# Product of the probabilities between the halves of the next x product; output one tile later; x cast ahead of the probabilities

## The diff under test

TensorE issues the product of the probabilities of t - 1 behind the first two chunks of half 0 of t instead of ahead of half 0. DVE writes the output of t - 2 between the maxima and the inverse of t, instead of the output of t - 1 at the end of the step; the first residual sum of t - 1 goes behind the inverse. ACT casts x of t + 2 ahead of the probabilities of t instead of behind the variance. The signal at the end of an x product follows from the last chunk of the call.

```diff
@@ ACT step
                 if real(t):
                     exponents(t, k)
+                if real(t + 2):
+                    x_hi(t + 2, k + 2)
+                if real(t):
                     probabilities(t, k)
                 if real(t - 1):
                     variance(t - 1, k - 1)
-                if real(t + 2):
-                    x_hi(t + 2, k + 2)
@@ x_product
-                if c == KC - 1:
+                if chunks[-1] == KC - 1:
                     mm.then_inc(s_ready if h == 1 else x_done, 1)
@@ PE step
                     x_product(t, k, 1, range(1, KC))
+                    x_product(t, k, 0, range(0, KC // 2))
                 if real(t - 1):
                     p_product(t - 1, k - 1)
                 if real(t):
-                    x_product(t, k, 0, range(KC))
+                    x_product(t, k, 0, range(KC // 2, KC))
@@ DVE step
                 if real(t):
                     maxima(t, k)
-                if real(t - 1):
-                    x1_rows(t - 1, k - 1)
+                if real(t - 2):
+                    output(t - 2, k - 2)
                 if real(t):
                     inverse(t, k)
                 if real(t - 1):
+                    x1_rows(t - 1, k - 1)
                     x1_mean(t - 1, k - 1)
...
                 if real(t):
                     p_lo(t, k)
-                if real(t - 1):
+                else:
                     output(t - 1, k - 1)
```

## What the kernel has to compute

```python
# x: (4, 2048, 512); ctx: (4, 77, 512); all float32
s = einsum('bsd,bvd->bsv', layernorm(x), ctx)
x = x + tanh(g_xattn) * einsum('bsv,bvd->bsd', softmax(s), ctx)
w = W + up_aux @ (lora_up @ (lora_down @ down_aux))
x = x + tanh(g_ffn) * (layernorm(x) @ w.T + b)
```

## Baseline

| quantity | before |
|---|---|
| time, median of 3 runs (lowest to highest) | 330.93 us (330.9 to 331.8) |
| the profiled execution: time, span | 329.33 us, 327.3 us |
| granted TensorE clock, share of full speed | 0.994 |
| PE busy | 305.4 us (93%), 2072 instructions |
| DVE, ACT, POOL busy | 225.5 (69%), 184.7 (56%), 223.5 us (68%) |
| one output, DVE (L652), mean | 735 ns |
| one variance, ACT (L386), mean | 709 ns |
| one cast of x, ACT (L357), mean | 616 ns |
| the 4 transposes of the context (L455), in one batch | 0.43 us |

### Its profile

One profiled execution on the slowest core, in us unless ns is written; L12 is line 12 of the kernel. 1 busy time (PEld: TensorE's weight loads), 2 busy tenths in 40 slices (PEclk: granted clock), 3 DMA queues, 4 the chain that ended last, 5 costly groups with the idle time before them and its releaser, 6 DMA issues.

```text
span 327.3 us, 6478 instructions
## 1 busy us (share of the span) xinstructions
PE 305.4 (93%) x2072; PEld 282.6 (86%) x2072; DVE 225.5 (69%) x745; ACT 184.7 (56%) x546; POOL 223.5 (68%) x271
## 2 busy tenths in 40 slices
PE   4787999999999999999999999999999999999991
PEld 0566999978889999988889999988798999999991
DVE  3684677777387777686667777767477776777754
ACT  1673665555565566745466655555456656665552
POOL 3136777676567788757477777776657887777762
PEclk9999999999999999999999999999999999999997
DMA  7946354345387655555097765553278864444112
GB/s 208 414 170 177 113 190 186 156 151 193 111 255 243 223 196 192 192 194 193 33 268 251 252 226 192 194 182 105 102 252 246 240 252 151 179 173 156 68 53 77
DMA packets 17755, 60.60 MB, mean 185 GB/s; under 512 B 2360, under 2 KB 2360, under 8 KB 17722
## 3 DMA queue, kind: packets, MB, share of 16 engines
q1 hardware_dynamic: 17074, 59.26, 52.9%
q10 hardware_dynamic: 648, 0.95, 0.9%
HBM read 35.84 MB, written 16.78 MB: 161 GB/s over the span
## 4 chain that ended last, share of the span: by engine, by line
PE 82%; ACT 5%; DVE 4%; DMA 4%; issue 3%; SPq 1%; POOLq 0%; POOL 0%; DVEq 0%; ACTq 0%
PE y_ps L480 57%; PE a_ps L503 10%; PE y_ps L508 8%; PE c_ps L470 3%; DMA w_rows<-in_w 3%; PE y_ps L488 2%; ACT squares L386 2%; DVE x L614 1%; DMA stacks<-v_lo 1%; DVE v_lo L560 1%; ACT xT L357 1%; SPq L220 1%; PE a_ps L470 1%; PE y_ps L537 1%; PE y_ps L546 1%
## 5 line engine op out<-in xcount | busy, mean ns | idle before, releaser
L480 PE MATMUL y_ps<-wc,xT 128*128 128x334 f32 (+1 forms) x1536 | 228.5, 302 | 0.0
L480 PEld LDWEIGHTS y_ps<-wc,xT 128*128 128x128 f32 x1536 | 210.0, 189 | 1.8
L292 POOL TENSOR_TENSOR x_bias<-x,bias_g 128x512 f32<-128x512 f32 x63 | 81.3, 1291 | 74.3 <-DVE x L614 74.3
L280 POOL TENSOR_TENSOR xT<-xt_raw,xT 128x512 fp32r<-128x512 f32 x64 | 82.8, 1293 | 10.2 <-ACT xT L357 10.2
L372 ACT ACTIVATE expd<-y_ps,neg_max,rs 128x77 f32<-128x77 f32 x64 | 26.7, 418 | 99.2 <-DVE neg_max L604 99.2
L635 DVE TENSOR_TENSOR pT<-y_ps,pT 13x128 fp32r<-13x128 f32 x64 | 18.6, 291 | 77.6 <-ACT pT L363 77.6
L503 PE MATMUL a_ps<-stacks,pT 109*128 109x512 f32 (+1 forms) x128 | 42.1, 410 | 8.8 <-issue 4.7
L303 POOL TENSOR_TENSOR rs<-stat_eps,half_neg 128x2 f32<-128x2 f32 (+1 forms) x67 | 46.2, 689 | 5.2
L652 DVE SCALAR_TENSOR_TENSOR o_sb<-y_ps,rs,x_bias 128x512 f32<-128x512 f32 x64 | 47.0, 735 | 2.0 <-POOL rs L303 1.2
L386 ACT ACTIVATE squares<-x,x_nmean 128x512 f32<-128x512 f32 x64 | 45.4, 709 | 2.1 <-DVE x_nmean L622 2.1
L614 DVE SCALAR_TENSOR_TENSOR x<-a_ps,x_sb 128x512 f32<-128x512 f32 x64 | 43.6, 681 | 2.8 <-PE a_ps L503 2.3
(11 more groups left out here) (64 smaller groups left out, 178.8 us busy)
## 6 DMA issues: line engine op xcount, KB each, us to landing
xt_raw<-in_xt SPq DMA_DIRECT2D x32, 512.0 KB, 5.7
x_sb<-in_x SPq DMA_DIRECT2D x32, 512.0 KB, 5.0
out<-o_sb SPq DMA_DIRECT2D x31, 512.0 KB, 3.1
stacks<-v_hi SPq DMA_DIRECT2D x8, 308.0 KB
stacks<-v_hi SPq DMA_DIRECT2D x8, 256.0 KB
stacks<-v_lo SPq DMA_DIRECT2D x8, 256.0 KB
w_rows<-in_w ACTq DMA_DIRECT2D x1, 512.0 KB, 5.1
w_rows<-in_w SPq DMA_DIRECT2D x1, 512.0 KB, 8.3
```

Source lines behind the costliest of these rows:

```text
L280: pool.tensor_tensor(xT[:, k % TRING, 1, :, :], xt_raw[:, k % XRING // UNIT, k % UNIT, :, :], xT[:, k % TRING, 0, :, :].bitcast(F32), ALU. ...
L292: pool.tensor_tensor(x1_bias[:, q, :], x1[:, j, :], bias_g[:, :], ALU.add).then_inc(x1b_ready, 1)
L480: mm = pe.matmul(y_half(k, h)[:, 0:n], xT[:, k % TRING, part, c, :], wc[:, c, w, h * H:h * H + n], start=(c == 0 and part == 0 and w == 0) ...
```

## Measured

New time over old: 0.9635, so faster.

The changed kernel takes 319.01 us (median of 4 runs, 316.7 to 320.9), the kernel before in the same comparison 331.3 us: a ratio of 0.9635 with a 95% interval of 0.9598 to 0.9671. The profiled execution, the fastest of the four, took 316.71 us with a span of 314.9 us, against 329.33 and 327.3 us.

A forecast was written before the change was run, and what follows sets the result against it. TensorE was taken to bound most tiles, standing only in context tiles behind a DVE and ACT loop. The sum: 330.9 - 10.9 + 1.5 left over + 0.7 drain = 322.2, say 322 us, range 318.5 to 327.

The forecast's parts named there:

- an ordinary tile is bound by TensorE: Undisturbed tiles: 4.32 us from one start of half 0 to the next; the change removes nothing from that.
- the move of the output as the core: DVE: the 0.73 us output leaves the DVE and ACT loop for time in which DVE would wait for the exponents.
- the cast as a help: ACT: the wait for the inverse is hidden behind the 0.62 us cast of x.
- six matmuls of room: TensorE: the product of the probabilities may start six matmuls later, about 0.75 us.
- 10.9 us in which TensorE stands: Three batches with context work: TensorE stands about 3.6 us in each; 9 to 10 of the 10.9 us expected back.
- 0.7 us behind the last tile: Drain: the first residual sum and the variance come later, adding some 0.7 us (one variance).
- The 1.5: Context tiles: 1.5 us of TensorE's standing time counted as left over after the change.
- the 3.6 counted: 16 tiles with context work: 76.14 us, less tiles, extra context product and context transposes, leaves about 3.6 us per batch.
- The way to slower: Cast and output delay the transpose in every tile; 0.25 us in 64 tiles adds 16 us, about 336 us; slower 0.05.

## Review

### Why the prediction was right, and where it was off

The prediction was 322 us, in a range of 318.5 to 327, with faster at 0.9. Measured are 319.0 us against 331.3.

**What bounds the kernel.** The prediction said that an ordinary tile is bound by TensorE and gains nothing, and that all of the gain lies in the tiles in which the other engines also prepare the context of the next batch; 16 tiles, a whole batch, took 76.1 us where TensorE's work is about 72.5. That held: after the change an ordinary tile takes 4.33 us as before, and 16 tiles take 72.3 us. A kernel with the old order, but with DVE's context work of the later batches cut to 8 of 512 columns, took 324.2 us; so this work, as it met the old order, cost about half of the excess by itself.

**The main cause of the gain** is that a loop over DVE and ACT became shorter: low parts of the probabilities, output, maxima, exponents, probabilities, variance, cast of x, copies, and low parts again. Before, a tile with a context piece of 0.95 us took 5.22 us from one variance to the next, and no matmul stood in that chain; without the piece that is about 4.27 us, nearly as long as a tile of TensorE (4.33 us), so each context piece lengthened the tile. After, the loop goes through the maxima, the output, the residual sum, the variance and the copies, with the cast done meanwhile: from the maxima at 138.43 us to those at 142.42 us it takes 3.99 us with a context piece in it that holds the maxima back by 0.39, so about 3.6 without. Both moves did what the prediction said of them: the output (138.84 to 139.59 us) runs while ACT takes the exponents (138.91 to 139.42), and the probabilities follow the cast without a wait for the inverse. The number that shows the cause: DVE's and ACT's parts of the change together, with the product in its old place, gave 322.9 us and 73.0 us for 16 tiles, against 76.1 before and 72.3 with the whole change.

**The parts need one another**, which the prediction did not say. It described the move of the output as the core, the cast as a help, and the later place of the product as six matmuls of room. Alone, the later product gave 329.8 us: TensorE's wait moved from the product to the next transpose, which is fed by the same loop. DVE's part alone gave 335.5 us, slower than before: the output delays the residual sum and the variance, and the cast behind the variance then delays the copies in all tiles. ACT's part alone gave 331.2 us: the cast delays the variance, POOL's power behind it, and with that the output, which still closes DVE's step. Moving the output one tile back takes away this wait; moving the cast takes away the one that DVE's part brings. Of the pairs, DVE's part with the later product gave 325.2 us; the later product with ACT's part, without DVE's, was not run.

**The terms of the sum.** The prediction counted 10.9 us in which TensorE stands in the three batches with context work, left 1.5 of them as not recovered, and added 0.7 us behind the last tile. The 1.5 is the mis-sized term: 3.7 to 3.8 us per 16 tiles came back, all of it and a little more than the 3.6 counted, with TensorE busy for 80.00 us of a stretch of 80. The reason is the product's place: with it put back alone, the product stood for 0.39 us in the first context tile of a batch and for 0.35 us in the one with ACT's last context piece, and 16 tiles took 0.7 us longer. The drain behind the last tile grew by 0.5 us, not 0.7: from the last transpose of probabilities to the start of the last output it took 4.78 us before and 5.31 after; TensorE's wait ahead of the last product grew from 1.05 to 1.37 us, and the last residual sum, behind an output now, follows this product by 0.2 us more. The start was not in the sum: the first product waits for context rows to land, and after the change six matmuls (0.71 us) are done ahead of this wait. This product also started 0.9 us earlier (27.04 against 27.95 us), but among the profiled kernels of this study it started anywhere from 27.0 to 30.0 us, so those 0.9 us can't be put down to the change. Three times 3.75 (measured twice), 0.7 and 0.9, less 0.5, make 12.3 us, and the two profiled spans differ by 12.4. The forecast of 8.7 us less was thus short by the 1.5, by about 0.5 in the excess and the drain, and by the 1.6 at the start.

**The way to slower** that was named, a transpose that misses its place in every tile, did not come in the whole change: in an ordinary tile the probabilities end at 109.45 us and the transpose loads at 110.07 us. In part it did happen with the single parts: with the later product alone TensorE stood 5.4 us ahead of transposes.

### What to carry to other kernels

Where one engine is the bound but stands now and then, follow the chain of waits from one occurrence of an instruction to its next one in the neighbouring tile: if no instruction of the bounding engine is in it, that loop has a length of its own, and giving the bounding engine more room only moves its wait. Shorten the loop by moving work out that the loop doesn't need (here the output, one tile later) into time in which an engine waits for another. Such moves are to be tried together as well as one by one: here the three parts gave -1.3, +4.3 and 0 us alone, and -12.3 us together.

### What the runs showed of the hardware

Two DVE context pieces took 0.73 and 0.47 us after, but 0.94 and 0.68 us before. Before, they started while POOL's subtraction (L280) still ran for 0.4 us (144.65 and 149.86 us, with POOL busy from 143.77 to 145.05 and from 148.98 to 150.26). In the first batch the longer one took 0.74 us at a time when POOL had nothing to do (19.36 us). After, they started ahead of POOL's subtraction; the first still ran when POOL began, and there POOL took 1.40 instead of 1.29 us:

```profile
138.18 1.40 POOL L280 TENSOR_TENSOR xT<-xt_raw,xT 128x512 fp32r<-128x512 f32 x1
```

In the kernel with all but ACT's part the two started within 0.02 us of each other; there the DVE pieces kept their 0.73 and 0.47 us, and POOL took 1.91 and 1.64 us, 0.62 and 0.35 longer:

```profile
141.91 1.91 POOL L280 TENSOR_TENSOR xT<-xt_raw,xT 128x512 fp32r<-128x512 f32 x1
141.93 0.73 DVE L561 SCALAR_TENSOR_TENSOR v_lo<-c_rows,tg,v_hi 77x512 fp32r<-77x512 f32 x1
...
146.79 1.64 POOL L280 TENSOR_TENSOR xT<-xt_raw,xT 128x512 fp32r<-128x512 f32 x1
146.80 0.47 DVE L577 TENSOR_SCALAR c_cent<-c_rows,c_mv 77x512 f32<-77x512 f32 x1
```

A third context piece, which reads PSUM, took 0.73 us before and after. The Trainium skill ("SBUF — State Buffer", SBUF: two separate sides) says that DVE and GpSimd share a pair of ports, and that a DVE operation with two SBUF inputs or in a two-port mode and a GpSimd operation hold it in turn, "the other fully blocks". The traces agree in direction: wherever one of these two pieces overlaps POOL's subtraction, one of the two is lengthened, while POOL's small power (L303, 137.51 to 138.21 us) overlaps the first piece after and neither is. Before, the 0.21 us by which the pieces were longer are less than the 0.4 us of overlap that the records show, so a full block is not shown. So the new order also saved about 0.2 us in each of two context tiles; this was not tried by itself.

In the kernel with all but TensorE's part, TensorE stood for 2.07 us ahead of the first product, and the granted clock from 29 to 33 us was 0.66, a mixture of its two levels of 1.2 and 2.4 GHz (1.00 up to 30 us, 0.50 from 31 to 33); 15 weight loads took 2.87 us there instead of 1.89. In the kernel before, a wait of 2.05 us at the same place was followed by a clock of 1.00. The profiled execution of the kernel with all but TensorE's part thus holds some 1.4 us (3.02 less 1.89 and 1.68 less 1.39 us of the chain) of a slow clock at the start. Three of its four runs had a mean granted clock of 0.988 and spans of 320.6 to 321.0 us, the fourth 0.996 and 318.6 us. So a part of the 3.9 us between this kernel and the whole change is the clock, and what the place of the product is worth is better read from the 16 tiles, 73.0 against 72.3 us.
